# A query stage over five PSUM banks, with its order of work rewritten, in a fused attention and experts kernel

## The diff under test

In `lead` the six results rotate over five banks (the one of part "p", the two of the experts' "f" and the two accumulators, all unused by then). The wait ahead of a result now looks five slots back, so only hT1 shares a bank, with xT0. hT1 has its own place and no longer waits until hT0 is read. The order of calls in `lead` is rewritten on ScalarE, VectorE and TensorE. The other stages keep their banks and their orders. No operation is added or removed.

```diff
+        LEAD_BANKS = {"p": ppb + fpb + acc}
...
-                    "xT0", "xT1")}, ()),
+                    "xT0", "xT1")}, (), LEAD_BANKS),
...
             def bank(self, name):
                 part, n = self.plan.where[name]
-                return BANKS[part][n % len(BANKS[part])]
+                return self.plan.banks[part][n % len(self.plan.banks[part])]
...
             def lead():                                  # ScalarE
                 begin("lead")
-                norm_x(0); split_high(0); evac_xT(0); early_consts(); split_high(1); norm_x(1); split_high(2)
-                square_q(0); evac_xT(1); exp_table(); exp_a(); square_q(1); h_high(0); h_high(1)
+                norm_x(0); split_high(0); evac_xT(0); norm_x(1); early_consts(); split_high(1); split_high(2)
+                evac_xT(1); square_q(0); exp_table(); exp_a(); h_high(0); square_q(1); h_high(1)
...
             def lead():                                  # VectorE
                 begin("lead")
-                moments_px(); split_low(0); x_low(0); early_consts(); rope(0); x_low(1); norm_q(0); rope(1)
-                split_low(2); split_low(1); norm_q(1); h_low(0); h_low(1); negate_a()
+                moments_px(); split_low(0); x_low(0); early_consts(); split_low(1); rope(0); x_low(1); split_low(2)
+                norm_q(0); rope(1); h_low(0); norm_q(1); h_low(1); negate_a()
...
             def slot(name):                              # TensorE
                 part, n = way.plan.where[name]
-                w = len(BANKS[part])
+                w = len(way.plan.banks[part])
...
             def h_by_channel(s):
                 pe.wait_ge(sem["qn_ready"], s + 1)
-                if s:
+                if s and way.bank("hT1") is way.bank("hT0"):
                     pe.wait_ge(s_hT, 1)
                     b = way.bank("hT1")
                 else:
-                    b = slot("hT0")
+                    b = slot(f"hT{s}")
...
             def lead():
                 begin("lead", "p")
                 early_consts(); x_by_channel(0); weights_split(0); project_q(0); x_by_channel(1); project_q(1)
-                settled("p_out_DVE", "xn_ready"); h_by_channel(0); settled("p_out_ACT"); h_by_channel(1)
-                settled("qn_ready")
+                h_by_channel(0); h_by_channel(1); read_out("q1")
+                settled("p_out_DVE", "xn_ready"); settled("p_out_ACT"); settled("qn_ready")
```

More of the change, by code:

```diff
@@ L151, in build, with __init__ @@
         BANKS = {"p": ppb, "a": apb, "f": fpb}
+        LEAD_BANKS = {"p": ppb + fpb + acc}
         class Plan:
-            def __init__(self, slots, freed, conv):
-                self.slots, self.freed, self.conv = slots, freed, conv
+            def __init__(self, slots, freed, conv, banks=BANKS):
+                self.slots, self.freed, self.conv, self.banks = slots, freed, conv, banks
                 self.where = {s[0]: (part, n) for part in slots for n, s in enumerate(slots[part])}
```

## The program it belongs to

```python
x = L0_attn_x                                    # (32, 512, 256)
h = _layernorm(x)
q = apply_rope((h @ W_in.T)[..., :256])          # 16 heads of 16, the query part alone is used
residual = q
h = rmsnorm(q, norm_pre_w)
zxbcdt = h @ W_zxbcdt.T                          # gates z, states xBC, steps dt
...                                              # convolution, scan in chunks, gated rmsnorm
out = y @ W_out.T + residual
x = x + _layernorm(out)
x = x + _layernorm(ffn(_layernorm(x)))           # shared and routed experts
```

## The kernel as it stood

| what | value |
|---|---|
| time, median of 3 | 3097.95 us (3097.56 to 3101.03) |
| profiled execution | 3097.12 us, span 3095.5 us |
| TensorE busy over the span | 3013.1 us (97%) |
| VectorE, ScalarE, GpSimd busy | 2401.3 us (78%), 1911.0 us (62%), 2052.0 us (66%) |
| first product of `first` begins | 34.26 us after the span's start |
| TensorE busy in the first 34.20 us | 10.15 us |
| VectorE, ScalarE, GpSimd busy there | 13.03, 12.96, 7.76 us |
| DMA share and rate there | 0.70, 223 GB/s |
| last weight loads issued | 19.70 us to 24.86 us |

### Profiler output for the unedited kernel

One profiled execution on the slowest core, in us unless ns is written; L12 is line 12 of the kernel. 1 busy time (PEld: TensorE's weight loads), 2 busy tenths in 40 slices (PEclk: granted clock), 3 DMA queues, 4 the chain that ended last, 5 costly groups with the idle time before them and its releaser, 6 DMA issues. The chain is left out here.

```text
span 3095.5 us, 65583 instructions
## 1 busy us (share of the span) xinstructions
PE 3013.1 (97%) x21248; PEld 2563.6 (83%) x21248; DVE 2401.3 (78%) x5232; ACT 1911.0 (62%) x4117; POOL 2052.0 (66%) x2311
## 2 busy tenths in 40 slices
PE   5799999999999999999999999999999999999997
PEld 4688888888888888888888888888888888888876
DVE  5877887778887778887778887778787778877763
ACT  5566665666666566666556666566666666666562
POOL 2477666677666677666677666776666776666774
PEclk8999999999999999999999999999999999999998
DMA  3122222222222222222222222222222232222222
GB/s 127 42 70 90 75 79 64 68 68 89 75 67 69 71 74 82 79 68 62 65 88 79 79 69 61 68 89 78 80 62 68 68 89 75 77 67 68 68 77 48
DMA packets 153546, 227.35 MB, mean 73 GB/s; under 512 B 30624, under 2 KB 98976, under 8 KB 153504
## 3 DMA queue, kind: packets, MB, share of 16 engines
q1 hardware_dynamic: 136608, 210.05, 21.2%
q0 software_dynamic: 16896, 16.78, 3.5%
HBM read 174.87 MB, written 35.13 MB: 68 GB/s over the span
## 5 line engine op out<-in xcount | busy, mean ns | idle before, releaser
L659 POOL TENSOR_TENSOR hidL<-hid,hidH 128x512 fp32r<-128x512 f32 x384 | 559.5, 1457 | 166.8 <-ACT hidH L914 159.0
L914 ACT CAST hidH<-hid 128x512 fp32r<-128x512 f32 x384 | 236.9, 617 | 430.4 <-POOL hid L654 366.5
L1130 DVE SCALAR_TENSOR_TENSOR xc<-apb,cw,xc 128x511 f32<-128x511 f32 (+2 forms) x576 | 428.1, 748 | 77.3 <-ACT xc L834 49.2
L1626 PE MATMUL acc<-WDH,hidH 128*128 128x256 f32 x1536 | 456.3, 297 | 7.4 <-POOLq L661 4.4
L1626 PE MATMUL acc<-WDH,hidL 128*128 128x256 f32 x1536 | 429.5, 280 | 0.0
L1626 PE MATMUL acc<-WDL,hidH 128*128 128x256 f32 x1536 | 429.3, 279 | 0.0
L654 POOL TENSOR_TENSOR hid<-hid,cb 128x512 f32<-128x512 f32 x256 | 346.9, 1355 | 40.1 <-POOL zs L630 13.1
L1253 DVE TENSOR_TENSOR hid<-hid,fpb 128x512 f32<-128x512 f32 x384 | 259.9, 677 | 98.8 <-PE fpb L1448 87.7
L1448 PE MATMUL fpb<-fTh,UH 128*128 128x512 f32 x768 | 336.5, 438 | 0.0
L1448 PE MATMUL fpb<-fTh,GH 128*128 128x512 f32 x768 | 317.3, 413 | 0.4 <-DVEq L1041 0.4
L852 ACT ACTIVATE seg<-seg,acs 128x128 f32<-128x128 f32 x1024 | 313.4, 389 | 3.8 <-POOL seg L614 3.3
(11 more groups left out here) (191 smaller groups left out, 8624.0 us busy)
## 6 DMA issues: line engine op xcount, KB each, us to landing
seg<-acs_row SPq DMA_DIRECT2D x128, 512.0 KB, 4.4
cb<-c_row SPq DMA_DIRECT2D x512, 128.0 KB, 2.9
xsP<-in_x SPq DMA_DIRECT2D x32, 512.0 KB, 3.6
xc<-qrot SPq DMA_DIRECT2D x32, 512.0 KB, 3.3
xc<-in_x SPq DMA_DIRECT2D x32, 512.0 KB, 4.3
out<-xc SPq DMA_DIRECT2D x32, 512.0 KB, 2.9
out<-xn POOLq DMA_DIRECT2D x32, 512.0 KB, 6.3
ZL_loaded<-in_wzx_t SPq DMA_DIRECT2D x2, 512.0 KB, 4.6
```

The source lines that it names most:

```text
L659: own.do(G.tensor_tensor(hidL[:, j % 2, :], hid[:, j % 2, :], hidH[:, j % 2, :].bitcast(fp32), ALU.subtract))
L914: A.copy(hidH[:, j % 2, :], hid[:, j % 2, :]).then_inc(sem["hidden_high"], 1)
L1130: ins = V.scalar_tensor_tensor(xc[:, b, s:], src[:, 0:T - s], cw[:, b, TAPS - 1 - s:TAPS - s], xc[:, b, s:], ALU.mult, ALU.add)
L1626: ins = nc.tensor.matmul(dst, l[:, w, tk], r[:, j, :], start=j == 0 and t % 2 == 0 and n == 0, stop=j == HB - 1 and n == 2, skip_group_che ...
```

## Expected

The first 34.26 us were taken as bound by a chain of dependent steps over four engines. Savings of 2.2, 1.2 and 0.6 us start the next stage 4.0 us earlier: 3094.0 us, range 3091.3 to 3097.3 us.

## Measured

Run time stayed within half a per cent, down by 0.23%.

The changed kernel took 3089.4 us (median of 13 executions, 3087.29 to 3093.82) beside 3097.94 us for the kernel before in the same set. The ratio is 0.9977, with a 95% interval of 0.9969 to 0.9985: 7.1 us faster, between 4.6 and 9.6 us. The ratio is taken over the fast executions alone, without one of the kernel before that took 4921.77 us; the two medians are 8.5 us apart. A second comparison of the same two kernels gave 0.9982 (0.9973 to 0.9991), 5.5 us. A gain of 5.4 us, a ratio of 0.9983, lies in both intervals, and it is what the traces show at the end of the changed stage. The spans of the two traces, 3095.5 and 3089.5 us, are 6.0 us apart.

What follows compares the result with a forecast made beforehand.

Steps and rivals of the forecast that it cites:

- That the end moves as the start does: After the first 34.26 us: what is saved there moves every later stage forward by the same amount, order and work unchanged.
- The first term: Second half's transposition, given its own bank, follows the first query product; second GpSimd sum starts at 23.2 us: 2.2 us.
- The slower case: ZL split delays first rotary step 2 us, both GpSimd sums take 2.51 us; next stage 1.3 us later, 3099.3 us.
- The second term: Second GpSimd sum, 2.51 us beside the ZL split, has the split out of its way: 1.2 us saved.
- The third term: Last transposition, input ready at 30.83 us, no longer waits until 31.57 us for its bank: 0.6 us saved.
- The weight transfer: First weight the next stage splits lands at 29.2 us, just in time; much more than 4 us could not be kept.

Runs made afterwards that it cites:

- three variants: Kernel before delayed by eight ScalarE copies; changed kernel with the old ScalarE and VectorE orders; changed kernel with ZL splits put back: ratios 1.0018, 0.9996, 0.9986.

## Looking back

### Why the prediction was wrong in size and right in mechanism

**The main cause.** The kernel is faster because the query stage of the first sequence, in which TensorE mostly waits, ends 5.37 us earlier: the first product of the next stage begins at 28.89 us in place of 34.26 us. With that start alone put back by 5.2 us of copies, in the otherwise unchanged new kernel, the ratio to the kernel before was 0.9995 (0.9986 to 1.0004), no gain that can be measured, and the spans of the two traces were 3095.3 and 3095.5 us. With the kernel before delayed by the same copies it was 1.0018, 5.6 us slower.

**That the end moves as the start does** was predicted, and held. Starts 5.2 us later, 1.8 us earlier, 4.2 us earlier and 5.5 us earlier than in the kernel before gave times 5.6 us longer and 1.2, 4.3 and 5.5 us shorter, each with an interval of about 2.8 us to either side. Traces of three variants whose loops ran at the same rate are sharper: with starts at 30.02, 32.48 and 39.47 us the spans were 3079.5, 3081.9 and 3088.0 us.

**The first term was mis-sized, and this is the step that failed.** The prediction let the second GpSimd sum begin at 23.2 us in place of 25.46 us, a gain of 2.2 us. It began at 22.09 us, a gain of 3.37 us. The 1.1 us too little came from a cost ascribed to the two splits of ZL. Of the 3.4 us by which the transposition of the second half was to come earlier, the prediction took off about 1.15 us, with no sum of its own for them: the first rotary step would stand behind one split, and the other would run into the first GpSimd sum. With both splits put back behind the second rotary step, the second sum began at 21.89 us in place of 22.09 us, so ahead of it they cost 0.20 us. The first split began at 13.72 us, took 1.56 us, and was all but finished when the first query product was: the rotary step began at 15.20 us (15.13 us in the kernel before). The first GpSimd sum had begun at 16.62 us, ahead of the second split at 17.24 us, and was not stretched (1.27 us); the split took 2.02 us instead and ended while VectorE waited for the scale of the first half anyway. In the new kernel the last thing that the second rotary step waited for was the norm of the first half (20.13 us, the step at 20.66 us), and not the second query product, which ended at 19.05 us.

**The slower case** that the prediction names, a start 1.3 us later, does not follow from its own terms. A first rotary step 2 us later and a first sum stretched by 1.25 us, added to the measured 22.09 us, put the second sum at 25.3 us, still ahead of the 25.46 us of the kernel before. With that sum at 2.51 us and the wait for the bank gone, the start would not be later.

**The second term held.** The second GpSimd sum was to take 1.2 us less without the ZL splits beside it. It took 1.26 us in place of 2.51 us. With the splits put back behind the second rotary step it took 2.51 us again and the stage started 1.13 us later than in the changed kernel (1.33 us from the sum on, less the 0.20 us ahead of it). The Trainium skill, on its page "GPSIMD Engine Reference", section "8. Key points", says that GpSimd shares its SBUF interfaces with VectorE and names VectorE instructions with two SBUF inputs among those that contend. The split is such an instruction, and the 2.51 against 1.26 us agree.

**The third term held.** The last transposition was to lose a wait of 0.6 us for its bank. It lost 0.69 us: the distance from the norm of the second half to it fell from 1.36 to 0.67 us, and to the same 0.67 us with the banks alone and the old orders.

**The weight transfer did not take the gain back.** The prediction had the first weight that the next stage splits land at 29.2 us, just in time, and concluded that much more than 4 us could not be kept. It was issued 0.78 us earlier with the rest, landed at 28.2 us, and ScalarE waited 0.32 us for it beside the chain. The conclusion was wrong: 5.37 us were kept, since the chain to the first products does not pass through that split.

**The range.** With 5.4 us for 4.0 the forecast would have been 3092.6 us. The second comparison gave 3092.4 us, inside the range of 3091.3 to 3097.3 us. The first gave 3089.4 us, below it, and 0.23% faster where 90% had been given to a change within 0.2%. So the mis-sized term explains 1.4 us of the miss, and the rest stays open. By the ratio, a gain of 7.1 us, the rest is 1.7 us and within its interval; by the medians it is 3.2 us. In the first pair of traces the loop of the new kernel ran 0.04 us per iteration faster, most of which was gone by the last stage: the spans are 6.0 us apart. In the repetition, loops at the same rate gave 5.5 us. Of one and the same kernel a single execution took 3096.92 us, with its loop traced at 93.51 us per iteration, and ten others 3082.25 to 3087.55 us, so the loop's rate can move by more than the whole gain. Whether it moved in the first comparison is not shown.

### What to carry to other kernels

In a stage where all engines mostly wait, look for the order of work as well as for the buffer: the four extra banks alone brought 1.8 us, and the orders that made use of them brought the other 3.6 us (what the orders bring without the banks was not tried). Work off the chain is best priced by the hole in which it lies: two splits of 1.6 and 2.0 us cost 0.2 us in two waits of VectorE, and 1.3 us beside a GpSimd sum on the chain. A gain at the start of a pipeline whose loop is full arrived at the end to within 1 us here, but only once. At 0.2% of the time it is smaller than the 11.8 us between the two rates at which this loop was traced, so compare kernels on one chip and look at the period of the loop in each trace.

### What the runs showed of the hardware

- A VectorE instruction with two SBUF inputs and a GpSimd instruction took turns rather than sharing, and the one that had started first was not slowed. In the kernel before, the first ZL split started 0.16 us before the GpSimd sum and took 1.55 us; the sum took 2.51 us; and the second split, which began while the sum was under way, took 2.56 us. In the changed kernel the first sum started 0.6 us before the second split and took 1.27 us; the split took 2.02 us in place of 1.56.
- A GpSimd instruction of 128x2 elements took 0.19 us or about 0.5 us when it began 0.01 to 0.07 us after such a VectorE instruction. In the slow cases it ended 0.53 us after that instruction had begun, wherever in between it started. The kernel's loop took 93.11 us per iteration with the fast case and 93.48 to 93.54 us with the slow one.
- The second query product of the changed kernel ran with a product every 0.12 us, where the same products of the kernel before began every 0.21 us. TensorE of the changed kernel had worked almost without a pause from 12.2 to 16 us; in the kernel before it had been idle for 3.48 us. Timeline of TensorE in the changed kernel:

```profile
17.38 0.39 PE L1449 MATMUL acc<-WQH,xTh 128*128 128x256 f32 x1 [1.40 <-DVE xTl L1077]
17.60 0.28 PE L1449 MATMUL acc<-WQL,xTh 128*128 128x256 f32 x1
17.72 0.28 PE L1449 MATMUL acc<-WQH,xTl 128*128 128x256 f32 x1
17.83 0.28 PE L1449 MATMUL acc<-WQH,xTh 128*128 128x256 f32 x1
```

  These are the two levels of the clock, 2.4 and 1.2 GHz. The granted clock was 0.55 on average from 22 to 29 us, where TensorE was busy for 1.22 us, and 0.51 from 29 to 33 us, where it was busy throughout. The faster product gained nothing on the chain: it ended at 19.05 us, and its reader was held until 20.66 us by the norm of the first half.
- The clock column showed 1.00 over the whole first stage of the kernel before, although its products began every 0.21 us, the lower level. Ahead of the first change of clock that the record holds, the spacing of the products tells the level and the column does not.
